# Moving eight feed-forward tiles from chunk 2's scan slots to chunk 3's, and giving TensorE five of eight state sums in chunk 2

## The diff under test

The eight feed-forward tiles of chunk 3 leave ticks 48 to 62 and go to ticks 66, 68, ... 80, which scan chunk 3. Their results stay in SBUF, in buffers free by then (`wx`, `uo`, `xc`, `sgo`), and their silu is taken after the last slot; they are neither stored nor loaded. In chunk 2 TensorE sums five units where it summed three, and VectorE multiplies three units by C where it multiplied two, so Pool multiplies five. The quarters of the output projection are placed anew among the sums: in chunk 2 two in each tick, in chunk 3 three in a pair's first tick and one in its second (two and two before).

```diff
--- before.py
+++ after.py
@@ -46,8 +46,8 @@
 
 
 
-PE_U = (2, 3, 3, 8)
-DV_U = (2, 2, 2, 4)
+PE_U = (2, 3, 5, 8)
+DV_U = (2, 2, 3, 4)
 ADD_U = tuple(NU - u for u in PE_U)
 POOL_U = tuple(NU - u for u in DV_U)
 SAVE_U = tuple(u if c % HALVES < HALVES - 1 else 0 for c, u in enumerate(POOL_U))
@@ -89,15 +89,20 @@
 
 def has_f(t):
 
-    return MT < t < 2 * MT or 2 * MT <= t < XT and t % 2 == 0
+
+    return MT < t < 2 * MT or (2 * MT <= t < 3 * MT or XT < t < TAIL) and t % 2 == 0
 
 
 def n_f(t):
-    return t - MT + 1 if t < 2 * MT else MT + (t - 2 * MT) // 2 + 1
+    if t < 2 * MT:
+        return t - MT + 1
+    return MT + (t - 2 * MT) // 2 + 1 if t < XT else MT + OT + (t - XT) // 2
 
 
 def f_of(t):
-    return (t % 2, (t - MT) // 2) if t < 2 * MT else (t // MT, t % MT // 2)
+    if t < 2 * MT:
+        return t % 2, (t - MT) // 2
+    return (t // MT, t % MT // 2) if t < XT else (NC - 1, (t - XT) // 2 - 1)
 
 
 def lagged(t):
@@ -111,11 +116,11 @@
 
 
 def n_f_of(c, i):
-    return 2 * i + c + 1 if c < 2 else n_f(MT * c + 2 * i)
+    return 2 * i + c + 1 if c < 2 else MT + OT * (c - 2) + i + 1
 
 
 def n_wf(t):
-    return (t - MT) // 2 + 1
+    return (t - MT) // 2 + 1 if t < XT else 2 * OT + (t - XT) // 2
 
 
 def adds(gs, q):
@@ -189,6 +194,12 @@
 
         def p_f(t):
             return p_s0 if t == MT else p_s1
+
+        def f_late(i):
+
+            if i < 4:
+                return wx[:, i // 2, i % 2 * T:(i % 2 + 1) * T]
+            return (uo[:, 0, :], uo[:, 1, :], xc[:], sgo[:])[i - 4]
 
         def p_x(t):
             return ps[6 * (t % 2)] if t < MT else ps[0]
@@ -317,9 +328,10 @@
 
             def load_rest(no):
                 sp.wait_ge(st_o, 16 * no)
-                sp.wait_ge(st_g, 16 * n_f_of(no // OT, no % OT))
                 sp.dma_start(xo[:], xt[no // OT, no % OT]).then_inc(ld_r, 16)
-                sp.dma_start(go[:], g_d[no // OT, no % OT]).then_inc(ld_r, 16)
+                if no < OT * (NC - 1):
+                    sp.wait_ge(st_g, 16 * n_f_of(no // OT, no % OT))
+                    sp.dma_start(go[:], g_d[no // OT, no % OT]).then_inc(ld_r, 16)
 
             def x_stores(gx):
                 sp.wait_ge(act_u, gx + 1)
@@ -428,10 +440,15 @@
                     sp.dma_start(wf[:], w_f[0]).then_inc(ld_f, 16)
                     load_g(MT)
                     load_g(MT + 1)
-                if has_f(t) and (t % 2 == 1 or t >= 2 * MT) and n_f(t) < n_f(XT - 2):
+                if has_f(t) and t < XT and (t % 2 == 1 or t >= 2 * MT):
                     sp.wait_ge(pe_f, n_f(t))
                     sp.wait_ge(act_fc, n_f(t))
                     i = (f_of(t)[1] + 1) % OT
+                    sp.dma_start(wf[:], w_f[i]).then_inc(ld_f, 16)
+                if XT < t - 1 < TAIL - 1 and has_f(t - 1):
+                    sp.wait_ge(pe_f, n_f(t - 1))
+                    sp.wait_ge(act_fc, n_f(t - 1))
+                    i = f_of(t - 1)[1] + 1
                     sp.dma_start(wf[:], w_f[i]).then_inc(ld_f, 16)
                 if t % MT == MT - 1 and MT < t < XT - 1:
                     sp.wait_ge(pe_g, t - MT + 1)
@@ -598,6 +615,9 @@
                     if t == MT:
                         pe.wait_ge(ld_zp, 16 * 2)
                         pe.wait_ge(act_sg0, 1)
+                    elif t > XT:
+                        pe.wait_ge(act_sg, XT - MT)
+                        pe.wait_ge(act_fc, n_f(t) - 1)
                     else:
                         pe.wait_ge(act_sg, t - MT)
                 for k in range(KH // 2 * part, KH // 2 * (part + 1)):
@@ -631,7 +651,7 @@
                     elif no <= OT * (NC - 1):
                         pe.wait_ge(dve_o, no)
                     else:
-                        pe.wait_ge(act_sg, XT - MT)
+                        pe.wait_ge(act_fc, n_f(TAIL - 1))
                         pe.wait_ge(dve_o, no - 1)
                 for k in range(MT // 4 * r, MT // 4 * (r + 1)):
                     ins = mm(bank, wo[:, k * P:(k + 1) * P], yb[:, k, :], start=(k == 0), stop=(k == MT - 1))
@@ -684,6 +704,8 @@
                         feed_forward(t, 1)
                     else:
                         gate_part(t, 0)
+                        if t % MT == 0:
+                            z_of(t - MT)
                         sums(gs, 1)
                         gate_part(t, 1)
                     sums(gs, 2)
@@ -698,27 +720,48 @@
                         gate0(t)
                     if t >= OLAG and j == 0:
                         quarter(no, 0)
+                        sums(gs, 3)
                         quarter(no, 1)
-                    if t >= OLAG and (j == 1) == (no % OT == 0):
+                    if t >= OLAG and (j == 1) == (no % OT == 0 or t > 3 * MT):
                         quarter(no, 2)
                     if t >= OLAG and j == 1:
+                        sums(gs, 3)
                         quarter(no, 3)
+                    sums(gs, 4)
                 elif t == XT:
                     rows_of(t - 1)
-                    quarter(no, 3)
+                    quarter(no, 2)
                     mean_squares(t // MT - 1)
                     sums(gs, 0)
                     sums(gs, 1)
                     z_of(t - MT)
                     sums(gs, 2)
+                    quarter(no, 3)
+                    sums(gs, 3)
+                    sums(gs, 4)
                 elif t < TAIL:
                     if t < TAIL - 1:
                         z_of(t - MT)
-                    quarter(no, 2 * j)
-                    sums(gs, 0)
-                    sums(gs, 1)
-                    quarter(no, 2 * j + 1)
-                    for q in range(2, NU):
+                    if j == 0:
+                        quarter(no, 0)
+                        sums(gs, 0)
+                        sums(gs, 1)
+                        quarter(no, 1)
+                        sums(gs, 2)
+                        sums(gs, 3)
+                        if no % OT > 0:
+                            quarter(no, 2)
+                    else:
+                        if no % OT == 0:
+                            quarter(no, 2)
+                        quarter(no, 3)
+                        sums(gs, 0)
+                        sums(gs, 1)
+                        feed_forward(t, 0)
+                        sums(gs, 2)
+                        sums(gs, 3)
+                        feed_forward(t, 1)
+                    for q in range(4, NU):
                         sums(gs, q)
                 else:
                     quarter(no, 2 * j)
@@ -793,12 +836,21 @@
                 f(uo[:, t % 2, :], xc[:], ACT.Silu).then_inc(act_u, 1)
 
             def f_to(t):
+                if t > XT:
+                    return f_late(f_of(t)[1])
                 return xo[:] if t == MT else fo[:]
 
             def f_copy(t):
                 act.wait_ge(pe_f, n_f(t))
                 act.wait_ge(ld_f, 16 * n_wf(t))
-                if t > LAG:
+                if t > XT:
+                    act.wait_ge(pe_x, XT)
+                    act.wait_ge(pe_ss, XT)
+                    act.wait_ge(act_u, XT)
+                    act.wait_ge(st_u[0], 16 * XT // 2)
+                    act.wait_ge(st_u[1], 16 * XT // 2)
+                    act.wait_ge(st_sg, 16 * (XT - MT))
+                elif t > LAG:
                     act.wait_ge(st_g, 16 * (n_f(t) - 1))
                 f(f_to(t), p_f(t), ACT.Identity, bias=wf[:, FW - 1:FW]).then_inc(act_fc, 1)
 
@@ -934,6 +986,8 @@
                 if more and not rows:
                     z_first(gs + 1)
                 exps(gs, 2)
+                if t - 1 > XT and has_f(t - 1):
+                    f_copy(t - 1)
                 save(gs, 1)
                 if rows:
                     roots(t // MT - 1)
@@ -968,6 +1022,11 @@
                 exps(gs, 7)
                 save(gs, 6)
 
+            f_copy(TAIL - 1)
+            nc.scalar.preload_act_table_set("silu_and_others")
+            for i in range(OT):
+                f_out(XT + 2 + 2 * i)
+
         @block.vector
         def _(dve):
             v = nc.vector
@@ -1152,8 +1211,14 @@
             def rest(no):
                 bank = p_s1 if no >= OT * (NC - 1) and no % 2 else p_s0
                 dve.wait_ge(pe_o, 2 * no + 2)
-                dve.wait_ge(ld_r, 32 * (no + 1))
-                v.tensor_tensor(bank, bank, go[:], ALU.mult).then_inc(dve_po, 1)
+                if no < OT * (NC - 1):
+                    gate = go[:]
+                    dve.wait_ge(ld_r, 32 * (no + 1))
+                else:
+                    gate = f_late(no % OT)
+                    dve.wait_ge(act_f, n_f_of(NC - 1, no % OT))
+                    dve.wait_ge(ld_r, 16 * (no + 1 + OT * (NC - 1)))
+                v.tensor_tensor(bank, bank, gate, ALU.mult).then_inc(dve_po, 1)
                 dve.wait_ge(dve_po, no + 1)
                 v.tensor_tensor(xo[:], bank, xo[:], ALU.add).then_inc(dve_o, 1)
 
```

## The computation

```python
xn = layernorm(x)
# s = state-space block: D_IN = 2048 channels, N = 16 states
proj = xn @ W_in.T;  x, gate = proj[..., :D_IN], proj[..., D_IN:]
x = silu(causal_conv4(x, conv_w) + conv_b)
ts, Bm, Cm = split(x @ W_x.T);  each is divided by its root mean square
dt = softplus(ts @ W_dt.T + b_dt);  A = -exp(A_log)
def step(state, inp):
    dA = exp(dt_t[..., None] * A)
    state = state * dA + (dt_t * u_t)[..., None] * B_t[:, None, :]
    y = einsum('bdn,bn->bd', state, C_t)
s = ((y + x * D) * silu(gate)) @ W_out.T
# g = silu(feed-forward): one 1024 x 1024 product, plus a rank-32 part
H = xn @ W.T + b;  z = xn @ A_ffn
delta = ((z * p_mix) @ Bmat) * scaling        # p_mix from a router
out = x + s * silu(H + delta)
```

## Baseline

| | |
|---|---|
| median of 3 runs | 2543.76 us (2543.21 to 2547.82) |
| the profiled execution | 2546.14 us, its span 2543.9 us |
| TensorE (PE) busy | 2301.1 us (90%) |
| VectorE (DVE) busy | 2098.4 us (82%) |
| GpSimd (POOL) busy | 2003.9 us (79%) |
| ScalarE (ACT) busy | 1296.1 us (51%) |
| mean granted TensorE clock | 0.96 |
| DMA | 301.32 MB, mean 118 GB/s |

### Its profile

How to read it: one execution, slowest core, us unless ns; L and a number is a source line. 1 busy time by engine, 2 the same in 40 slices (tenths; PEclk the granted TensorE clock), 3 DMA queues, 4 the chain that set the end, 5 groups by cost and what they waited for, 6 DMA issues and landing times.

```text
span 2543.9 us, 19717 instructions
## 1 busy us (share of the span) xinstructions
PE 2301.1 (90%) x5404; PEld 982.4 (39%) x5404; DVE 2098.4 (82%) x2547; ACT 1296.1 (51%) x2306; POOL 2003.9 (79%) x869
## 2 busy tenths in 40 slices
PE   7998999999998999999998999999994888888789
PEld 4553444444433343333433333334331333333334
DVE  4433999999997999999998888988889999999901
ACT  4654556666555555555556546554554444544300
POOL 0004899999997899898988998988889999999700
PEclk9998999999998999999999999999997999999999
DMA  4445223333336422233247422332325211211233
GB/s 153 154 145 194 90 81 104 105 100 104 104 114 260 151 95 98 100 120 117 99 129 291 137 95 93 119 121 95 113 78 224 95 65 56 78 64 57 91 133 115
DMA packets 137581, 301.32 MB, mean 118 GB/s; under 512 B 22208, under 2 KB 38848, under 8 KB 133376
## 3 DMA queue, kind: packets, MB, share of 16 engines
q1 hardware_dynamic: 137472, 300.07, 34.8%
HBM read 228.18 MB, written 71.70 MB: 118 GB/s over the span
## 4 chain that ended last, share of the span: by engine, by line
PE 46%; DVE 23%; POOL 18%; issue 7%; ACT 5%; DMA 1%; SPq 0%; DVEq 0%; ACTq 0%; POOLq 0%
PE ps L530 16%; POOL hb L1247 11%; PE ps L604 9%; PE ps L619 8%; DVE hb L1107 8%; DVE da L1107 7%; POOL hb L1259 6%; PE ps L637 6%; DVE ps L1136 3%; ACT da L868 3%; DVE hb L1124 2%; PE da L530 2%; PE ps L606 1%; PE ps L495 1%; PE ps L554 1%
## 5 line engine op out<-in xcount | busy, mean ns | idle before, releaser
L1247 POOL TENSOR_TENSOR hb<-dtu,bb 128x1024 f32<-128x1024 f32 x512 | 1193.4, 2358 | 46.3 <-DVE dtu L1092 46.3
L868 ACT ACTIVATE da<-ndt,aex 128x512 f32<-128x512 f32 x1024 | 682.5, 686 | 857.2 <-DVE hb L1124 596.1
L1259 POOL TENSOR_TENSOR hb<-hb,cb 128x1024 f32<-128x1024 f32 x352 | 828.6, 2357 | 178.5 <-ACT states L875 120.3
L619 PE MATMUL ps<-hb,idt 128*128 128x512 f32 x1024 | 508.4, 632 | 122.7 <-POOL hb L1259 94.5
L637 PE MATMUL ps<-yb,wo 128*128 128x512 f32 x1024 | 474.7, 618 | 59.8 <-DVE xo L1158 49.6
L1107 DVE TENSOR_TENSOR_SCAN hb<-da,hb 128x512 f32<-128x512 f32 x384 | 454.4, 1210 | 42.7 <-ACT da L868 41.6
L1136 DVE TENSOR_TENSOR ps<-ps,hb 128x512 f32<-128x512 f32 x512 | 348.0, 680 | 105.2 <-PE ps L619 97.5
L1107 DVE TENSOR_TENSOR_SCAN hb<-da,states,hb 128x512 f32<-128x512 f32 x320 | 392.2, 1267 | 16.1 <-ACT da L868 15.3
L530 PE MATMUL ps<-xn,wx 128*128 128x512 f32 x768 | 347.2, 605 | 9.3 <-issue 5.2
L619 PEld LDWEIGHTS ps<-hb,idt 128*128 128x128 f32 x1024 | 194.7, 198 | 407.6 <-issue 211.8
L530 PE MATMUL ps<-xn,wg 128*128 128x512 f32 x768 | 343.2, 597 | 3.4 <-DVE yb L1065 2.5
(11 more groups left out here) (127 smaller groups left out, 1724.0 us busy)
## 6 DMA issues: line engine op xcount, KB each, us to landing
wx<-w_in SPq DMA_DIRECT2D x64, 512.0 KB, 3.6
wo<-w_o SPq DMA_DIRECT2D x64, 512.0 KB, 3.4
wg<-w_g SPq DMA_DIRECT2D x48, 512.0 KB, 3.6
u_d<-uo SPq DMA_DIRECT2D x64, 256.0 KB, 2.0
ui<-u_d SPq DMA_DIRECT2D x64, 256.0 KB, 3.2
bb<-bc_d SPq DMA_DIRECT2D x16, 1024.0 KB, 8.6
cb<-bc_d SPq DMA_DIRECT2D x16, 1024.0 KB, 6.6
sgi<-sg_d SPq DMA_DIRECT2D x64, 256.0 KB, 2.8
```

Of the source, the lines that this page charges most:

```text
L619: ins = mm(p_y, idt[:], hb[:, q, n, :], start=(q == 0 and n == 0), stop=(q == PE_U[c] - 1 and n == U - 1))
L868: f(da[:, n, :], ndt[:, gs % 2, :], ACT.Exp, scale=aex[:, gs % 2, k:k + 1]).then_inc(act_da, 1)
L1247: nc.gpsimd.tensor_tensor(hb[:, q], w, bb[:, q * U:(q + 1) * U, :], ALU.mult).then_inc(pool_b, 1)
L1259: nc.gpsimd.tensor_tensor(hb[:, q], hb[:, q], cb[:, q * U:(q + 1) * U, :], ALU.mult).then_inc(pool_c, 1)
```

## Measured

The kernel now needs 3.9% more time.

The changed kernel takes 2645.46 us (median of 4 runs, 2642.03 to 2648.41), the kernel before beside it 2545.03 us: ratio 1.0393, 95% interval 1.0375 to 1.0412. The change costs 100 us. In the profiled execution (2648.41 us, span 2646.6) every engine but TensorE is busy for a smaller share than before. The first line gives each engine's busy us, share and instructions. PEclk is TensorE's granted clock in 40 slices of 66.2 us, in tenths of full speed.

A forecast was written before the change was run, and what follows sets the result against it. It took a loop between TensorE and VectorE to set chunk 2's slot, not busy time. From 2543.8 us, +38 for the loop, +12 in chunk 3 and +6 for the clock gave 2600 us, 8 in 10 between 2550 and 2645.

The forecast's parts named there:

- Busy time has room, the loop sets the slot: Chunk 2: engines need some 31 us per slot, but TensorE and VectorE waiting on each other make it 38.8 us.
- +38 us for that loop: Chunk 2: waiting for the fifth sum makes each slot 2.4 us longer than 36.4 us, 16 times.
- +6 us for the clock in chunk 2: Chunk 2: TensorE will idle some 7 us per slot and may lose clock there, adding 6 us.
- +12 us in chunk 3: Chunk 3: 72 matmuls and a third projection quarter in late-starting slots cost 1.5 us per pair of slots.
- The other way, to 2515 us: Chunk 2: if VectorE need not wait for the fifth sum, slots fall to about 34 us; faster given 0.14.

## Afterwards

### Why the prediction had the right mechanism and too small a sum

It forecast 2600 us, with 8 in 10 between 2550 and 2645, and the kernel took 2645.5: slower was right, +56 us was little more than half of +100. The main cause is the new split of chunk 2's sums. With the two tables of chunk 2 put back alone, all else changed, the kernel took 2565.9 us, 79.6 us less.

- **Busy time has room, the loop sets the slot: right.** The prediction counted about 31 us of work per slot of chunk 2 on each of three engines, and forecast 38.8 us, because VectorE's first addition waits for the fifth sum, behind 27 matmuls, and the next slot's first sum waits for what VectorE does after it. With the clock kept up by filling matmuls the slots took 38.1 us: 23.6 from the first sum to VectorE's first addition, where it had 24.2, and 14.5 from there to the next first sum, as it had. What closes the loop is not the gated output but, half a microsecond later, Pool's first product by C, which also waits for VectorE. With the fifth sum moved ahead of one 3.43 us projection quarter, and nothing else changed, the kernel took 2578.2 us, 67 us less.
- **+38 us for that loop: right in size, in part by luck.** With TensorE kept at full clock, chunk 2's sixteen slots took 613.0 us against 578.5 before the change, +34.5. The terms it lists come to more than it wrote: 54 instructions of 0.436 us are 23.5 us, not 23.3, and five scans of 1.21 us with thirteen operations of 0.68 us are 14.9, not 14.5. With them the slot is 39.3 us and the term +46.
- **+6 us for the clock in chunk 2: the step that failed.** It measured 40.5 us: 653.5 us for chunk 2 as changed, 613.0 with TensorE's idle time filled. The prediction saw that TensorE would idle some 7 us per slot (it idled 6.48), and had a row of before in which eight instructions after 4.8 us of idle time took 6.63 us, yet it priced the clock at a seventh of what it came to. In slot after slot the clock falls to 1.2 GHz, the first sum takes 3.78 us instead of 1.98 and half the gate 4.77 instead of 3.60, 3.0 us together, and both lie on the loop. In the kernel before, the clock fell in eight of chunk 2's slots, and the same instructions took some 17 us longer there for it (an estimate from their lengths). That is inside the 36.4 us per slot that the prediction started from; after, the clock falls in fifteen slots, so some 24 of the 40.5 us are new with the change. No run filled the idle time of the kernel before. Six more matmuls per slot in the idle time, 5.1 us of work that computes nothing needed, brought 2645.5 down to 2604.5 us; the granted clock from 1480 to 1900 us rose from 0.88 to 1.00:

```profile
1480.00:1900.00 420.00, 355.20 (x745) 149.15 (x744) 321.85 (x402) 193.57 (x358) 311.66 (x136) 0.88 0.25 82
```

```profile
1480.00:1900.00 420.00, 405.38 (x927) 171.63 (x926) 344.48 (x432) 208.92 (x386) 333.61 (x144) 1.00 0.26 87
```

(Columns: the stretch and its length, busy us and instructions of TensorE, its weight loads, VectorE, ScalarE and Pool, then the granted clock, DMA share and GB/s; first the changed kernel, then the one with the filling.) The Trainium skill describes this pattern in "TensorE: Matmul & The Clock Gate", section "HAM oscillation — how this bites in real kernels": a loop in which the array waits once per tile pays the return from half clock in every tile. By that, the trace agrees: it is paid in every slot, here for a wait on VectorE and Pool (6.48 us a slot), where the page's example waits for a DMA.
- **+12 us in chunk 3: right in kind, half in size.** It measured +26.1 us. With the third quarter moved back to the pair's second tick, chunk 3 took 8.6 us less; with the eight tiles' matmuls left out as well, it took 447.2 us, as before the change, so the tiles cost 17.5 us. The prediction named both and summed neither from the timeline: per pair TensorE has 59 matmuls of 0.86 us, 50.6 us, and 4.8 us idle and some 2 to 3 us of low clock behind it; that makes about 58 us, where a pair had taken 56.2.
- **The other way, to 2515 us, did not open.** It needed VectorE not to wait for the fifth sum. VectorE waited 8.4 or 9.2 us for it in the slots. Nor was the tiles' leaving worth much to chunk 2: with the old split it took 571.6 us without the tiles, 578.5 with them, although 54 us of TensorE's work had gone, since TensorE then idled 4.7 to 6.7 us in nearly every slot and its clock fell each time. With filling matmuls in that kernel too it came to 2550.0 us, within half a per cent of before: in its profile the chunk-2 slots in which the clock held took 34.1 us in the mean, and the four in which it fell 37.3.

By stretch: chunk 2 has -6.9 us for the moved tiles and quarters and +81.9 for the split, 75.0 together, of which 40.5 go when TensorE's idle time is filled; chunk 3 has 8.6 for the quarter and 17.5 for the tiles. The split is two tables, TensorE's sums and VectorE's products, and they were not put back one at a time.

### What to carry to other kernels

Shifting work to an engine with room pays only if its place in that engine's order isn't behind everything else on a loop between two engines: follow one turn of the loop, from the first wait to the same wait one slot later, before adding up busy times. When the new schedule leaves TensorE idle for several microseconds in every slot, price the lower clock in every slot too, from a row of the same trace that follows such a gap, and ask what else could run there. Taking work off TensorE can then save almost nothing.

### What the runs showed of the hardware

TensorE's clock went down and came back inside one 41 us slot, slot after slot: after 6.48 us of idle time the granted clock was 0.50 in the first sum, and 1.00 again in the second. Ahead of the first sum of a chunk-2 slot it fell, in these kernels, after every idle time from 3.35 to 6.67 us, and held after 0.4, 1.3 and 2.4 us. In between it went either way: it fell after 2.57 us in one slot, and after 3.04 us in slot after slot of the kernel with the fifth sum moved; it held after 3.05, 3.08 and 3.23 us in single slots.

A kernel with 90 more matmuls was 41 us faster for it. The low clock costs the instructions right after the idle time, here 3.0 us a slot, and in this kernel those are on the loop that sets the slot.
